# Attention scores with single-pass operands: heads split into two parts and stacked by copies between partitions

**Profiler page.** How to read it: one execution, slowest core, us unless ns; L and a number is a source line. 1 busy time by engine, 2 the same in 40 slices (tenths; PEclk the granted TensorE clock), 3 DMA queues, 4 the chain that set the end, 5 groups by cost and what they waited for, 6 DMA issues and landing times. The chain is left out here.

```text
span 1210.2 us, 23974 instructions
## 1 busy us (share of the span) xinstructions
PE 954.2 (79%) x6328; PEld 540.4 (45%) x6329; DVE 733.4 (61%) x2256; ACT 555.2 (46%) x1177; POOL 702.1 (58%) x893
## 2 busy tenths in 40 slices
PE   5576775499999999999999964565319999989885
PEld 1254554244444444444444434554305555555443
DVE  5247888356666666666666644777724444436776
ACT  6434554245555555555555533665504444431110
POOL 6267777567777777777777733777710000007885
PEclk8668876589999999999999985566559999999998
DMA  5000000000000000000000017553232222212222
GB/s 147 29 1 1 0 0 1 9 10 10 10 9 9 9 9 9 9 9 9 9 9 13 4 48 238 183 182 124 75 111 67 70 69 70 70 52 62 77 69 70
DMA packets 82486, 59.26 MB, mean 49 GB/s; under 512 B 8977, under 2 KB 75922, under 8 KB 82450
## 3 DMA queue, kind: packets, MB, share of 16 engines
q1 hardware_dynamic: 59202, 38.29, 10.5%
q10 hardware_dynamic: 19152, 12.17, 3.3%
q0 software_dynamic: 4096, 8.40, 2.4%
HBM read 29.46 MB, written 16.78 MB: 38 GB/s over the span
## 5 line engine op out<-in xcount | busy, mean ns | idle before, releaser
L749 ACT COPY second_sb<-s_ps 128x1024 f32<-128x1024 f32 x192 | 194.5, 1013 | 176.8 <-PE s_ps L627 121.7
L695 DVE TENSOR_TENSOR prod<-s_ps,second_sb 128x1024 f32<-128x1024 f32 x192 | 233.8, 1217 | 32.5 <-ACT second_sb L749 32.5
L1394 POOL DMA_INDIRECT f_routed<-expert_results,f_place_at x64 | 69.6, 1087 | 226.1 <-DVE f_place_at L1350 208.7
L726 POOL TENSOR_SCALAR_AFFINE_SELECT prod<-prod 128x512 f32<-128x512 f32 (+1 forms) x192 | 151.1, 787 | 81.0 <-DVE prod L695 80.8
L687 DVE TENSOR_TENSOR rot_parts<-job_ps,rot_table 128x512 f32<-128x512 f32 x128 | 88.5, 691 | 142.7 <-PE job_ps L604 142.7
L604 PE MATMUL job_ps<-n_sb,wproj 128*128 (+1 forms) x512 | 149.4, 415 | 5.4 <-POOL vpad L701 2.9
L627 PE MATMUL s_ps<-queries,keys 32*128 32x512 f32 x1024 | 147.2, 645 | 7.0 <-ACT second_sb L749 2.8
L604 PEld LDWEIGHTS job_ps<-n_sb,wproj 128*128 128x128 f32 x512 | 89.2, 194 | 110.1 <-DVE rot_parts L687 51.8
L732 POOL TENSOR_SCALAR queries<-rot,head_mask 128x256 f32<-128x256 f32 x128 | 115.8, 922 | 0.2 <-POOL rot L720 0.2
L1235 DVE TENSOR_TENSOR hid<-gu_ps,silu 128x256 f32<-128x256 f32 x95 | 40.3, 424 | 102.7 <-ACT silu L1259 102.7
L1217 PE MATMUL gu_ps<-w,xsT 128*128 x190 | 99.9, 608 | 0.0
(11 more groups left out here) (180 smaller groups left out, 1673.2 us busy)
## 6 DMA issues: line engine op xcount, KB each, us to landing
xs<-expert_rows SPq DMA_DIRECT2D x95, 64.0 KB, 1.8
expert_results<-res ACTq DMA_DIRECT2D x95, 64.0 KB, 1.6
x_sb<-in_L_attn_x SPq DMA_DIRECT2D x16, 256.0 KB, 2.8
xT<-n_sb SPq DMA_DIRECT2D x32, 128.0 KB, 2.0
yT<-n_sb SPq DMA_DIRECT2D x16, 256.0 KB, 2.4
w<-in_routed_gate SPq DMA_DIRECT2D x16, 256.0 KB
w<-in_routed_up SPq DMA_DIRECT2D x16, 256.0 KB
w<-in_routed_down SPq DMA_DIRECT2D x32, 128.0 KB
```

The costliest lines, as they stand in the source:

```text
L695: dve.tensor_tensor(prod[:, pair, piece, :, :], s1_ps[k % 2][:, :, :], second[:, k % 2, :, :], ALU.mult).then_inc(prod_done, 1)
L726: pool.affine_select(tile, tile, pattern=[[0, 2 * PIECE // width], [1, P]], compare_op=ALU.is_ge, fill=0.0, base=0, channel_multiplier=-1) ...
L749: act.copy(second[:, k % 2, :, :], s2_ps[:, :, :]).then_inc(second_out, 1)
L1394: pool.indirect_dma_start(out=routed[:, par, k * D:(k + 1) * D], out_offset=None, in_=results[:, :], in_offset=bass.IndirectOffsetOnAxis(a ...
```

**Timings so far.**

| | us |
|---|---|
| median of 3 runs | 1212.32 |
| the profiled execution, own time | 1212.21 |
| its span in the profile | 1210.2 |
| TensorE busy in the span | 954.2 |
| VectorE busy | 733.4 |
| ScalarE busy | 555.2 |
| GpSimd busy | 702.1 |
| TensorE busy from 300 to 600 us (attention), of 300 | 296.83 |
| VectorE / ScalarE / GpSimd busy there | 200.01 / 170.89 / 227.53 |
| granted TensorE clock there, share of full speed | 1.00 |

**Task.**

```python
x = x + _layernorm(_L0_attn_ref(_layernorm(x, axis=-1)), axis=-1)
x = x + _layernorm(_L0_ffn_ref(_layernorm(x, axis=-1), ...), axis=-1)
x = x + _layernorm(_L1_attn_ref(_layernorm(x, axis=-1), ...), axis=-1)
x = x + _layernorm(_L1_ffn_ref(_layernorm(x, axis=-1), ...), axis=-1)
...
# _L1_attn_ref
q1, k1 = (proj(Wq1), proj(Wk1))
q2, k2 = (proj(Wq2), proj(Wk2))
v = proj(Wv)
q1, k1 = (_apply_rotary(q1, cos, sin), _apply_rotary(k1, cos, sin))
q2, k2 = (_apply_rotary(q2, cos, sin), _apply_rotary(k2, cos, sin))
s1 = jnp.einsum('bqhd,bkhd->bhqk', q1, k1)
s2 = jnp.einsum('bqhd,bkhd->bhqk', q2, k2)
pattern = jnp.where(causal[None, None], s1 / D * (s2 / D), 0.0)
y = jnp.einsum('bhqk,bkhd->bqhd', pattern, v).reshape(B, T, C)
```

**Modification.** The rotated queries and keys are split into a high part (rounded to float32r, a ScalarE copy) and the rest (a subtraction on GpSimd). SyncE then issues 24 copies a batch, SBUF to SBUF, that put three products' operands of one head (high by high, high by rest, rest by high) side by side in the rows of a strip: each copy takes 32 partitions of 2 KB and writes every fourth partition. A strip of `queries` and `keys` now holds one head in each of four groups, rows that no copy writes are zero, and the head mask is gone. The score matmuls read float32r operands, 256 or 128 columns at a time, twice or four times as many. A batch's scores run two turns after its projection, not one. `value_rows` writes a second half of `yT_ps` and no longer `job_ps`. The adds of two jobs are one GpSimd instruction. GpSimd clears the four stacked buffers before the first turn. The rows of the projections are permuted on the host.

```diff
@@ -536,6 +535,9 @@
 STRIP = P // HS
 PIECES = 3
 PIECE = 2 * T
+SLOT_PARTS = ((0, 0), (0, 1), (1, 0))
+SLOTS = len(SLOT_PARTS)
+ROOM_FOR = STRIP // DK
 FP32R = mybir.dt.float32r
 
 
@@ -553,31 +555,34 @@
         def sem(name):
             return ctx.enter_context(nc.semaphore(name))
 
-        wproj, wv, table, head_mask, consts_in = attention_consts
+        wproj, wv, table, consts_in = attention_consts
         xT = sb("xT", [P, 2, T])
-        parts = sb("rot_parts", [P, 2, 2, T])
-        rot = sb("rot", [P, 2, T])
-        queries = [sb(f"queries{i}", [P, 2, HS, T]) for i in range(2)]
-        keys = [sb(f"keys{i}", [P, 2, T]) for i in range(2)]
+        parts = sb("rot_parts", [P, 2, 2, 2, T])
+        rot = sb("rot", [P, 2, 2, T])
+        split = [sb(f"split{i}", [P, 2, 2, 2, T], FP32R) for i in range(2)]
+        stacked = [[sb(f"{name}{i}", [P, HS, 2, T], FP32R) for i in range(2)] for name in ("queries", "keys")]
+        queries, keys = stacked
         vpad = [sb(f"vpad{i}", [P, J * H * STRIP]) for i in range(2)]
         second = sb("second_sb", [P, 2, 2, PIECE])
         prod = sb("prod", [P, 2, PIECES, 2, PIECE])
         s1_ps = [ps(f"s1_ps{i}", [P, 2, PIECE]) for i in range(2)]
         s2_ps = ps("s2_ps", [P, 2, PIECE])
         job_ps = ps("job_ps", [P, 2, T])
-        yT_ps = ps("yT_ps", [P, T])
-
-        vpad_zero = sem("c_vpad_zero")
+        yT_ps = ps("yT_ps", [P, 2, T])
+
+        cleared = sem("c_cleared")
         xT_in = [sem("c_xT0"), sem("c_xT1")]
-        jobs_done, job_out, rot_done, first_masked, second_masked, v_done, v_out = (
-            sem("c_" + n) for n in ("jobs", "jobout", "rot", "qmask1", "qmask2", "v", "vout"))
+        stacked_in = [[sem(f"c_stacked_{name}{i}") for i in range(2)] for name in ("q", "k")]
+        jobs_done, job_out, rot_done, high_done, rest_done, v_done, v_out = (
+            sem("c_" + n) for n in ("jobs", "jobout", "rot", "high", "rest", "v", "vout"))
         s1_done, s2_done, second_out, prod_done, masked, pv_done, yT_out = (
             sem("c_" + n) for n in ("s1", "s2", "second", "prod", "masked", "pv", "yT"))
         block = ctx.enter_context(nc.Block())
         JOBS, PAIRS = 4, HM // 2
         STEPS = PAIRS * PIECES
         JOB_AT = {0: 0, 1: 1, 3: 2, 4: 3}
-        SKEW = 2
+        SCORE, LAST = 2, 3
+        SKEW = LAST
 
         def strip_rows(kind, m):
 
@@ -586,7 +591,19 @@
 
         @block.sync
         def _(sp):
-            def turn(t, par, lo, hi):
+            sp.wait_ge(cleared, 3)
+
+            def turn(t, par, lo, hi):
+                q = (par + 1) % 2
+                if lo <= 1 <= hi:
+                    b = t - 1
+                    wait(sp, s1_done, (b - 1) * STEPS)
+                    for qk in range(2):
+                        sp.wait_ge(rest_done, 2 * b + qk + 1)
+                        for k in range(SLOTS):
+                            for g in range(HS):
+                                sp.dma_start(stacked[qk][q][k:P:ROOM_FOR, g, :, :].bitcast(FP32),
+                                             split[q][g * STRIP:(g + 1) * STRIP, qk, SLOT_PARTS[k][qk], :, :].bitcast(FP32)).then_inc(stacked_in[qk][q], 16)
                 if lo == 0:
                     wait(sp, v_done, t - 1)
                     sp.dma_start(xT[:, par, :], n_sb[:, bass.ds(t * T, T)]).then_inc(xT_in[par], 16)
@@ -594,8 +611,8 @@
 
         @block.tensor
         def _(pe):
-            pe.wait_ge(consts_in, 64)
-            pe.wait_ge(vpad_zero, 1)
+            pe.wait_ge(consts_in, 48)
+            pe.wait_ge(cleared, 3)
 
             def job(t, j):
 
@@ -604,39 +621,38 @@
                     last = pe.matmul(job_ps[:, s, :], lhsT=wproj[:, j, s, :], rhs=n_sb[:, bass.ds(t * T, T)], start=True, stop=True)
                 last.then_inc(jobs_done, 1)
 
-            def value_rows(b, q):
-
+            def value_rows(b, par):
+
+                pe.wait_ge(xT_in[par], (b - par) * 8 + 16)
+                wait(pe, yT_out, b)
                 for j in range(J):
-                    last = pe.matmul(job_ps[:, 0, j * D:(j + 1) * D], lhsT=xT[:, q, j * P:(j + 1) * P], rhs=wv[:, :], start=True, stop=True)
+                    last = pe.matmul(yT_ps[:, 1, j * D:(j + 1) * D], lhsT=xT[:, par, j * P:(j + 1) * P], rhs=wv[:, :], start=True, stop=True)
                 last.then_inc(v_done, 1)
 
-            def scores(b, q, k):
+            def scores(b, par, k):
 
                 n = b * STEPS + k
                 pair, piece = divmod(k, PIECES)
                 if k == 0:
-                    pe.wait_ge(rot_done, (b + 1) * JOBS)
-                    pe.wait_ge(first_masked, b + 1)
-                    pe.wait_ge(second_masked, b + 1)
+                    for qk in range(2):
+                        pe.wait_ge(stacked_in[qk][par], (b - par) * (SLOTS * HS * 8) + SLOTS * HS * 16)
                 wait(pe, second_out, n)
                 wait(pe, prod_done, n - 1)
-                for kind, dst, done in ((1, s2_ps, s2_done), (0, s1_ps[k % 2], s1_done)):
-                    for i in range(2):
-                        strip = strip_rows(kind, 2 * pair + i)
-                        if piece < 2:
-                            last = pe.matmul(dst[:, i, :], lhsT=keys[q][strip, kind, 0:P],
-                                             rhs=queries[q][strip, kind, 2 * piece:2 * piece + 2, :].rearrange("p s t -> p (s t)"),
-                                             start=True, stop=True)
-                        else:
-                            last = pe.matmul(dst[:, i, :].rearrange("p (s t) -> p s t", s=HS), lhsT=keys[q][strip, kind, P:T],
-                                             rhs=queries[q][strip, kind, :, P:T], start=True, stop=True)
-                    last.then_inc(done, 1)
-
-            def values(b, q, pair):
+                groups = range(2 * piece, 2 * piece + 2) if piece < 2 else range(HS)
+                first, width = (0, T) if piece < 2 else (P, P)
+                for c, g in enumerate(groups):
+                    for kind, dst, done in ((1, s2_ps, s2_done), (0, s1_ps[k % 2], s1_done)):
+                        for i in range(2):
+                            strip = strip_rows(kind, 2 * pair + i)
+                            last = pe.matmul(dst[:, i, c * width:(c + 1) * width], lhsT=keys[par][strip, g, kind, first:first + P],
+                                             rhs=queries[par][strip, g, kind, first:T], start=True, stop=True)
+                        if c == len(groups) - 1:
+                            last.then_inc(done, 1)
+
+            def values(b, par, pair):
 
                 if pair == 0:
                     pe.wait_ge(v_out, b + 1)
-                    wait(pe, yT_out, b)
                 pe.wait_ge(masked, b * STEPS + (pair + 1) * PIECES)
                 for i in range(2):
                     m = 2 * pair + i
@@ -647,46 +663,41 @@
                                 weighted = prod[:, pair, s // 2, i, (s % 2) * T:(s % 2 + 1) * T]
                             else:
                                 weighted = prod[:, pair, 2, i, s * P:(s + 1) * P]
-                            last = pe.matmul(yT_ps[s * STRIP:(s + 1) * STRIP, j * P:T], lhsT=vpad[q][:, head:head + STRIP],
+                            last = pe.matmul(yT_ps[s * STRIP:(s + 1) * STRIP, 0, j * P:T], lhsT=vpad[par][:, head:head + STRIP],
                                              rhs=weighted, start=(m == 0 and j == 0),
                                              stop=(m == HM - 1 and j == J - 1), skip_group_check=True)
                 last.then_inc(pv_done, 1)
 
             def turn(t, par, lo, hi):
-                q = (par + 1) % 2
-                scoring = lo <= 1 <= hi
+                scoring = lo <= SCORE <= hi
                 for k in range(STEPS):
                     if scoring:
-                        scores(t - 1, q, k)
+                        scores(t - SCORE, par, k)
                     if lo == 0 and k in JOB_AT:
-                        if k == 3 and scoring:
-                            pe.wait_ge(v_out, t)
                         job(t, JOB_AT[k])
-                    if k == 2:
-                        if lo <= 2 <= hi:
-                            values(t - 2, par, 1)
-                        if scoring:
-                            pe.wait_ge(xT_in[q], (t - 1 - q) * 8 + 16)
-                            pe.wait_ge(job_out, t * JOBS + 2 if lo == 0 else B * JOBS)
-                            value_rows(t - 1, q)
+                    if k == 2 and lo <= LAST <= hi:
+                        values(t - LAST, (par + 1) % 2, 1)
+                    if k == 3 and scoring:
+                        value_rows(t - SCORE, par)
                     if k == 5 and scoring:
-                        values(t - 1, q, 0)
+                        values(t - SCORE, par, 0)
             turns(pe, turn, B, SKEW)
 
         @block.vector
         def _(dve):
-            dve.wait_ge(consts_in, 64)
+            dve.wait_ge(consts_in, 48)
 
```

(129 more changed lines are left out.)

**After the run.** Change in run time: +6.1%.

The kernel after the change takes 1286.24 us (median of 4 runs, 1283.85 to 1288.28), the kernel before 1212.26 us in the same comparison: a ratio of 1.061, 95% interval 1.059 to 1.063. It is 74 us slower.

What follows compares the result with a forecast made beforehand. TensorE, without slack where the change acts, was taken to bound the kernel. About 31 batches at 1.7 us less save 53 us, filling and clearing add 19: 1212 - 53 + 19 = 1178 us, range 1145 to 1224.

Steps and rivals of the forecast that it cites:

- The step that failed: On SyncE's queue: an issue takes about 0.38 us with gap, 24 copies 9 us, plus 2 us to land: 11 us, hidden.
- the 12.9 us forecast for the turn: One batch in the attention, after the change: 12.9 us in place of 14.6, 1.7 less, over about 31 batches.
- The way to the other side: SyncE's queue sets the turn: 24 issues of 0.54 us, with landing 15 us; 1243 us; slower had chance 0.25.
- the landing: At the end of a batch's 24 copies: some 2 us to land, added to their issue time.
- the start: Before the first score: an extra turn of filling with 24 copies, and GpSimd's clearing of four buffers, 19 us more.
- the cheaper score matmuls: TensorE's score steps: 0.5 us with 256-column matmuls, up to 1.1 us for the two steps of 128 columns.
- 12 us of TensorE work: TensorE's turn in the attention: falls from about 15 to about 12 us as the scores take fewer passes.
- waiting for ScalarE: At a turn's end: ScalarE's rounding copy waits for GpSimd's late add, holding back the next s2 copy, perhaps 1 us.
- The copy of s2: In the loop beside the score matmuls and job: takes 1.01 us, said to begin 1.18 us after them.

**Why the prediction was wrong.**

The forecast was 1178 us (1145 to 1224) and faster at 0.72; the kernel took 1286 us.

**The main cause: SyncE cannot issue 24 copies a batch fast enough.** Each copy takes its queue 0.62 us, gap included, so 24 take 15.0 us and with the one copy of xT a turn 15.5 us, and the turn, the time of one batch, went from 14.6 to 16.2 us. Half as many instructions with the same bytes and rows (twelve merged copies of 128 KB in place of 24 of 64 KB) took the kernel from 1286.2 to 1221.2 us; half the bytes in as many instructions left it at 1288.3 us.

**The step that failed** was "an issue took 0.33 us for 64 KB and 0.49 us for others; I take about 0.38 us with the gap, so 24 take 9 us". The copies carry 64 KB, so the price was taken near that of the other 64 KB issue. But the bytes do not set it: copies of 32, 64 and 128 KB over 32 partitions all took 0.62 to 0.65 us, the last with twice the rows, and neighbouring target partitions in place of every fourth one did not change it. The nearest rows gave 0.33 to 0.50 us, and at 0.49 us the 24 copies already take 11.8 us, with the xT copy and the gaps of 0.7 us some 13.0 us, more than the 12.9 us forecast for the turn. With so wide a range in the one term that stood 24 times in the sum, the chances should have been nearer to even. What makes these copies dearer than the 0.33 us one stays open, and issuing some of them from another engine's queue was not tried.

**The way to the other side had the right queue and a wrong sum.** It was named, with 0.54 us an issue, a turn of 15 us and 1243 us. It reached 15 us by adding 2 us for the landing. The landing is not part of the queue's turn: a copy lands 2.1 us after its issue, while the next ones are being issued every 0.62 us. It also left out that the xT copy and the gaps between groups share the queue. At 0.54 us SyncE would have needed 13.0 + 0.5 + 0.7 = 14.2 us (an estimate), less than the 14.6 us of the kernel before; with the measured 0.62 us it needs 15.0 + 0.5 + 0.7 = 16.2 us, and that is the turn.

**The sum with the measured terms:** 31 turns x (16.2 - 14.6) = 50 us, and 20.6 us for the start, make 71; the span grew by 73.4 us. From the first score to the end of the last product with v the kernel took 525.7 us, before 474.6 us: 51 us more. The start was forecast at 19 us: the first score now comes 35.0 us after the first memset (229.26 to 264.27 us), before 14.4 us (230.35 to 244.75 us). That term was right.

**What the cheaper score matmuls saved came close in sum, by two misses that cancel, and only at the full clock.** The score steps took 0.51 and 0.67 us at the full clock (forecast 0.5 and up to 1.1; before 1.14). With the copies merged the turns took 12.7 us while the granted clock was 1.00, against 12.9 forecast. But the forecast was 12 us of TensorE work and perhaps 1 us of waiting for ScalarE; measured were 10.9 us of work and 1.8 us of waiting, of which 1.3 to 1.5 us were for the last copy to land. That the two made up for each other was luck. (The copy of s2 that the forecast has 1.18 us "after them" begins 1.18 us after the start of the score matmuls, at 403.76 us after 402.58, and no term of the sum uses it.) From 433 us on the clock fell to 0.77 to 0.89: the same work took 12.3 to 13.7 us, the waiting stayed at 1.8 to 1.9 us, now behind a ScalarE copy held up by GpSimd's add, and the turns took 14.1 to 15.5 us.

TensorE had been busy for 99% of the time before the change and is so no longer. The forecast had part of that wait, but not what it does to the clock. Three matmuls that nobody reads, put in ahead of the turn's first job, held the clock at 0.98 to 1.00 and took the kernel with merged copies from 1221.2 to 1200.5 us. So had the copies been off the path, as the forecast took them to be, 1178 us would still have been missed by about 43 us; in the change itself the issue price is all that is needed, as 1212 + 50 + 19 = 1281 us shows. There the clock costs nothing: with six unread matmuls in TensorE's wait it rose from 0.84 to 0.95, and the time stayed at 1287.6 us.

The Trainium skill, page "DMA: Bandwidth & Descriptors", section "Issuing engines are not separate DMA queues", says that the time a sequencer needs to initiate a DMA "is usually small relative to the DMA itself". Here it is not small in the way that counts: a copy landed 2.1 us after its issue, but landings overlap and the 0.62 us issues do not. The Trainium skill, on the same page under "Rules for kernel authors", advises merging many small transfers into a large one; the 65 us from merging agree. The Trainium skill, page "TensorE: Matmul & The Clock Gate", section "HAM oscillation — how this bites in real kernels", describes a matmul loop that waits for a DMA in every tile and starts each tile at the lower clock. The trace of the change agrees in part: from 300 to 600 us the first job after the wait took 1.79 to 2.08 us in eight of 18 turns and 1.13 to 1.20 us, as before the change, in the other ten. In the kernel with merged copies the clock fell too, although no wait of TensorE there was longer than 1.9 us from 300 to 600 us.

**What to carry to other kernels.**

Price a stream of copies by instructions on the issuing queue (here 0.62 to 0.65 us each for 32 to 128 KB over 32 partitions), add what else the queue issues but not the landings, and compare the sum with the turn; when a step is bought with copies, merge them first. When a change takes work from an engine that was always busy, price the rest of its work at the lower clock too (here 10.9 us of work became 12.3 to 13.7), or find what will keep it busy. Where the price range of one repeated term spans both signs of the result, say so in the chances.

**What the runs showed that was not expected.**

- An SBUF-to-SBUF copy over 32 partitions took SyncE's queue 0.62 us with rows of 1 or 2 KB, and 0.65 us with two rows of 2 KB per partition, against 0.33 us for a 64 KB store of zeros and 0.50 to 0.52 us for the xT copy over 128 partitions.
- The kernel with merged copies became 21 us faster by three unread matmuls a turn, while the clock stayed at 0.98 to 1.00 in place of 0.77 to 0.89.
- The clock did not fall at once: with merged copies it stayed at 1.00 from 365 to 425 us, then fell at 433 us, after a turn start with the same waits as in the turns before (1.46 and 0.32 us, before 1.42 and 0.35 us). It was 0.77 to 0.89 over all windows read after that, up to 600 us. Why it fell then and not before stays open.
